# Key preparation moved into the first expert stage, a PSUM ring of four banks and two-part value sums in attention

**Profile.** One profiled execution on the slowest core, in us unless ns is written; L12 is line 12 of the kernel. 1 busy time (PEld: TensorE's weight loads), 2 busy tenths in 40 slices (PEclk: granted clock), 3 DMA queues, 4 the chain that ended last, 5 costly groups with the idle time before them and its releaser, 6 DMA issues.

```text
span 800.2 us, 10489 instructions
## 1 busy us (share of the span) xinstructions
PE 666.8 (83%) x3468; PEld 434.4 (54%) x3469; DVE 532.6 (67%) x904; ACT 341.0 (43%) x457; POOL 171.6 (21%) x115
## 2 busy tenths in 40 slices
PE   6557777676799999949799999998607999999982
PEld 4122222236588888844344444434506888888871
DVE  5989999959956556554666776632385556655635
ACT  4524444455333334205145545453114665565530
POOL 0726566639400000000000000000003222222200
PEclk9578899987799999978679999999758999999996
DMA  5000000020011111030000000003705811111104
GB/s 138 0 0 0 0 0 0 1 65 14 27 41 39 39 39 52 1 100 6 0 1 2 1 1 2 2 1 123 256 1 196 296 33 39 33 39 33 33 14 165
DMA packets 29910, 36.65 MB, mean 46 GB/s; under 512 B 4470, under 2 KB 26224, under 8 KB 29872
## 3 DMA queue, kind: packets, MB, share of 16 engines
q1 hardware_dynamic: 26008, 30.12, 11.4%
q0 software_dynamic: 2208, 6.03, 2.4%
q10 hardware_dynamic: 1664, 0.11, 0.2%
HBM read 31.14 MB, written 5.11 MB: 45 GB/s over the span
## 4 chain that ended last, share of the span: by engine, by line
PE 67%; DVE 18%; issue 7%; POOL 5%; ACT 1%; DMA 1%; DVEq 0%; SPq 0%; POOLq 0%; ACTq 0%
PE ps L721 11%; PE ps L1565 10%; PE ps L1550 8%; PE ps L1029 7%; PE ps L733 6%; PE ps L1005 6%; DVE arena_high L324 4%; POOL arena_high L449 4%; PE ps L1052 4%; PE ps L1559 2%; PE ps L993 2%; DVE xn L180 1%; PE ps L1063 1%; PE ps L1114 1%; DVE arena L272 1%
## 5 line engine op out<-in xcount | busy, mean ns | idle before, releaser
L1179 DVE TENSOR_REDUCE arena<-ps 128x2 f32<-128x512 f32 x128 | 82.6, 687 | 47.8 <-PE ps L1005 47.7
L721 PE MATMUL ps<-xr,gu_r 128*128 128x512 f32 x384 | 95.1, 405 | 6.9 <-DVE gu_r L647 3.8
L1138 ACT ACTIVATE arena_high<-ps 128x1024 f32<-128x1024 f32 x64 | 65.5, 1024 | 82.7 <-PE ps L1036 79.6
L1005 PE MATMUL ps<-arena 32*128 32x512 f32 x256 | 97.6, 707 | 3.2 <-DVE arena L1179 3.2
L1655 DVE TENSOR_TENSOR up_r<-arena,up_r 128x1024 fp32r<-128x1024 f32 x46 | 56.3, 1225 | 65.1 <-ACT up_r L1607 65.1
L395 PE MATMUL ps<-arena_high,ident 128*128 128x512 f32 x128 | 68.0, 657 | 31.2 <-POOL arena_high L449 31.2
L185 POOL TENSOR_TENSOR rstd<-vareps,minushalf 128x8 f32<-128x8 f32 x4 | 6.6, 1659 | 395.0 <-DVE vareps L175 395.0
L1565 PE MATMUL ps<-arena,arena_high 128*128 x368 | 85.0, 385 | 1.9 <-ACT arena_high L1617 1.9
L721 PEld LDWEIGHTS ps<-xr,gu_r 128*128 128x128 f32 x384 | 74.1, 196 | 22.9 <-DVE gu_r L647 3.9
L449 POOL TENSOR_TENSOR arena_high<-arena_high,arena 128x1024 f32<-128x1024 f32 x32 | 74.6, 2350 | 49.1 <-ACT arena L501 19.1
L1029 PE MATMUL ps<-arena 32*128 32x512 f32 x256 | 77.9, 672 | 0.5 <-DVE arena L1197 0.5
(11 more groups left out here) (274 smaller groups left out, 1063.0 us busy)
## 6 DMA issues: line engine op xcount, KB each, us to landing
arena<-in_L_ffn_w SPq DMA_DIRECT2D x16, 1024.0 KB, 7.9
arena<-in_L_ffn_Wg SPq DMA_DIRECT2D x8, 256.0 KB, 3.0
arena<-in_L_ffn_Wu SPq DMA_DIRECT2D x8, 256.0 KB, 3.8
arena<-in_L_ffn_Wd SPq DMA_DIRECT2D x8, 256.0 KB, 2.8
X<-in_x SPq DMA_DIRECT2D x1, 1024.0 KB, 8.2
xn_d<-xn SPq DMA_DIRECT2D x1, 1024.0 KB, 4.4
xn<-y_d SPq DMA_DIRECT2D x2, 512.0 KB, 4.3
xnT<-y_d SPq DMA_DIRECT2D x2, 512.0 KB, 6.8
```

The lines of the kernel that those rows point to most:

```text
L721: mm = nc.tensor.matmul(ps[:, 2 * f + g, :], gu_r[:, slot, wp, g, c, f * P:(f + 1) * P], xr[:, xp, c, th * 512:(th + 1) * 512], start=(c = ...
L1005: nc.tensor.matmul(ps[:, ring_bank(n), :], group(qT, r)[:, un, q0:q0 + P], group(km, r)[:, un, b, 2 * jp:2 * jp + 2, :].rearrange("p j k - ...
L1138: nc.scalar.activation(probs[:, o % 2, kc, half, :, :, :].rearrange("p r j q -> p (r j q)"), ps[:, 2 * (p % 2):2 * (p % 2) + 2, :].rearran ...
L1179: v.tensor_reduce(out, ps[:, ring_bank(n), :].rearrange("p (j k) -> p j k", j=2), AX.X, ALU.max, negate=True).then_inc(T["ring"], 1)
```

**Starting point.**

| what | us |
|---|---|
| median of three runs | 803.45 |
| the profiled execution's own time | 801.98 |
| its span | 800.2 |
| PE busy | 666.8 (83%) |
| DVE busy | 532.6 (67%) |
| ACT busy | 341.0 (43%) |
| GpSimd (POOL) busy | 171.6 (21%) |
| ACT, one 128x512 tile read from PSUM (L759) | 0.60 mean |
| chain that ended last: PE, DVE, POOL | 67%, 18%, 5% |

**Reference program.**

```python
x = x + tanh(g_xattn[0]) * ssm(ctx, layernorm(x))          # 16 scans
x = x + tanh(g_ffn[0])   * experts_all(layernorm(x))       # golden-zone gate, 8 experts
x = x + tanh(g_xattn[1]) * attention(layernorm(x), ctx, pos, pos)
x = x + tanh(g_ffn[1])   * experts_top2(layernorm(x))
# attention:
q = rope((x @ Wq).reshape(b, n, 32, 8), pos); k, v = split(ctx @ Wkv); k = rope(k, pos)
w = softmax(einsum('bqhd,bkhd->bhqk', q, k) / sqrt(8))
attn = einsum('bhqk,bkhd->bqhd', w, v).reshape(b, n, 256) @ Wout + bout
# gate of the first experts:
fb = exp(-abs(sigmoid(x @ Wr / temperature) - 1/e) / 0.3); _, top2 = top_k(fb, 2)
```

**Patch.** GpSimd starts with the angles and takes the first layer norm's root after them; the swapped weights move behind the point at which the recurrence is ready to start (`S["far"]`). The keys wait for the third down-projection of the first experts (`M["dn"]`) and no longer for the end of the recurrence only. VectorE drops the eight copies into `before_all` and reads `before` by a broadcast view. In attention the ring has the banks 4, 5, 6 and 0, and the scores have the three banks 1 to 3 in place of four, one semaphore step and one exponential of 512 columns for each bank. `PV` is split into its two halves of the keys, and the first half runs one step earlier, at the end of a step. ScalarE copies the finished sums between the second and third exponential of a step.

```diff
@@ -510,7 +510,6 @@
 
         pair_gt = sb("pair_gt", [P, NT, EXPERTS * EXPERTS])
         pair_eq = sb("pair_eq", [P, NT, EXPERTS * EXPERTS])
-        before_all = sb("before_all", [P, NT, EXPERTS * EXPERTS])
         rank = sb("rank", [P, NT, EXPERTS])
         per_tile = sb("per_tile", [P, 4, NT])
         comb = sb("comb", [P, NT, EXPERTS])
@@ -536,7 +535,8 @@
                 link(v.tensor_tensor(gt, other, own, ALU.is_gt))
                 link(v.tensor_tensor(eq, other, own, ALU.is_equal))
             dve.wait_ge(dve_order, step_count[0])
-            then(dve, v.tensor_tensor(pair_eq[:, :, :], pair_eq[:, :, :], before_all[:, :, :], ALU.mult))
+            lower_no = before[:, :, :].rearrange("p e j -> p (e j)").unsqueeze(1).to_broadcast([P, NT, EXPERTS * EXPERTS])
+            then(dve, v.tensor_tensor(pair_eq[:, :, :], pair_eq[:, :, :], lower_no, ALU.mult))
             then(dve, v.tensor_tensor(pair_gt[:, :, :], pair_gt[:, :, :], pair_eq[:, :, :], ALU.add))
             then(dve, v.tensor_reduce(rank[:, :, :], pair_gt[:, :, :].rearrange("p t (e j) -> p t e j", e=EXPERTS),
                                       AX.X, ALU.add))
@@ -588,8 +588,6 @@
             dve.wait_ge(ld_before, 16)
             then(dve, v.reciprocal(temp[:, :], temp[:, :]))
             v.tensor_scalar(halfrt[:, :], temp[:, :], 0.5, None, ALU.mult).then_inc(M["ready"], 1)
-            for t in range(NT):
-                link(v.tensor_copy(before_all[:, t, :], before[:, :, :].rearrange("p e j -> p (e j)")))
             dve.sem_inc(M["h"], 2)
             split_x_dve(dve)
             low_dve(dve, 0, 0)
@@ -924,6 +922,8 @@
             pool.wait_ge(T["red"], 6)
             g.tensor_scalar(sin[:, :], sin[:, :], 3.1415925, -3.1415925, ALU.min, ALU.max).then_inc(T["red"], 1)
 
+        def swaps_pool(pool):
+            g = nc.gpsimd
             pool.wait_ge(T["w"], 48)
             for w, sw in ((wkv[:, 0:DM], wk_sw[:, :]), (wq.rearrange("p k n -> p (k n)"), wq_sw.rearrange("p k n -> p (k n)"))):
                 src = w.rearrange("p (n two) -> p n two", two=2)
@@ -936,7 +936,7 @@
         def keys_pool(pool):
             g = nc.gpsimd
             pool.wait_ge(T["marks"], 16)
-            pool.wait_ge(S["yT"], BATCH)
+            pool.wait_ge(M["dn"], 3)
             g.memset(m_cols.rearrange("p a b c -> p (a b c)"), 0.0).then_inc(T["mp"], 1)
             g.tensor_copy(ident_b[:, :], ident[:, :]).then_inc(T["kp"], 1)
             for s in range(2):
@@ -981,8 +981,17 @@
 
         ring = ring_places()
 
+        RING = (4, 5, 6, 0)
+
         def ring_bank(n):
-            return 4 + n % 3
+            return RING[n % len(RING)]
+
+        def ring_free(n):
+
+            return n - len(RING) + 1
+
+        def score_bank(m):
+            return 1 + m % 3
 
         def att_pe(pe):
 
@@ -999,8 +1008,10 @@
                 U, jp, qt = s // 4, (s // 2) % 2, s % 2
                 b, un = U // 2, U % 2
                 n = ring["A", s, r]
-                if n >= 3:
-                    pe.wait_ge(T["ring"], n - 2)
+                if n == 3:
+                    pe.wait_ge(T["rope"], 10)
+                if ring_free(n) > 0:
+                    pe.wait_ge(T["ring"], ring_free(n))
                 q0 = b * SEQ + qt * P
                 nc.tensor.matmul(ps[:, ring_bank(n), :], group(qT, r)[:, un, q0:q0 + P],
                                  group(km, r)[:, un, b, 2 * jp:2 * jp + 2, :].rearrange("p j k -> p (j k)"),
@@ -1020,45 +1031,43 @@
 
                 U, jp, kc = s // 4, (s // 2) % 2, s % 2
                 b, un = U // 2, U % 2
-                p = 2 * s + half
-                if p >= 2:
-                    pe.wait_ge(T["exp"], p - 1)
                 k0 = b * SEQ + kc * P
                 for i in range(2):
-                    r = 2 * (1 - half) + i
-                    nc.tensor.matmul(ps[:, 2 * (p % 2) + i, :], group(kT, r)[:, un, k0:k0 + P],
+                    r, m = 2 * (1 - half) + i, 4 * s + 2 * half + i
+                    if m >= 3:
+                        pe.wait_ge(T["exp"], m - 2)
+                    nc.tensor.matmul(ps[:, score_bank(m), :], group(kT, r)[:, un, k0:k0 + P],
                                      group(qm, r)[:, un, b, 2 * jp:2 * jp + 2, :].rearrange("p j q -> p (j q)"),
                                      start=True, stop=False, skip_group_check=True)
                 for k, r in scores:
                     A(k, r)
                 for i in range(2):
-                    r = 2 * (1 - half) + i
-                    mm = nc.tensor.matmul(ps[:, 2 * (p % 2) + i, :], group(pick, r)[:, jp, :],
-                                          group(mT, r)[:, U % 2, :, :].rearrange("p j q -> p (j q)"),
-                                          start=False, stop=True, skip_group_check=True)
-                mm.then_inc(T["B"], 1)
-
-            def PV(g):
+                    r, m = 2 * (1 - half) + i, 4 * s + 2 * half + i
+                    nc.tensor.matmul(ps[:, score_bank(m), :], group(pick, r)[:, jp, :],
+                                     group(mT, r)[:, U % 2, :, :].rearrange("p j q -> p (j q)"),
+                                     start=False, stop=True, skip_group_check=True).then_inc(T["B"], 1)
+
+            def PV(g, kc):
 
                 o, jj = g // 2, g % 2
                 U, jp = o // 2, o % 2
                 b, un = U // 2, U % 2
-                pe.wait_ge(T["exp"], 4 * o + 4)
-                if g:
+                pe.wait_ge(T["exp"], 8 * o + 4 * kc + 4)
+                if g and kc == 0:
                     pe.wait_ge(T["o"], g)
-                for kc in range(2):
-                    for r in range(4):
-                        head = 16 * un + 4 * r + 2 * jp + jj
-                        mm = nc.tensor.matmul(ps[32 * r:32 * r + HD + 1, 7, 0:256], v9[:, 2 * b + kc, head, :],
-                                              probs[:, o % 2, kc, 1 - r // 2, r % 2, jj, :], start=(kc == 0), stop=(kc == 1),
-                                              skip_group_check=True)
-                mm.then_inc(T["pv"], 1)
+                for r in range(4):
+                    head = 16 * un + 4 * r + 2 * jp + jj
+                    mm = nc.tensor.matmul(ps[32 * r:32 * r + HD + 1, 7, 0:256], v9[:, 2 * b + kc, head, :],
+                                          probs[:, o % 2, kc, 1 - r // 2, r % 2, jj, :], start=(kc == 0), stop=(kc == 1),
+                                          skip_group_check=True)
+                if kc == 1:
+                    mm.then_inc(T["pv"], 1)
 
             def outputs(g):
 
                 n = ring["O", g]
                 pe.wait_ge(T["o"], g + 1)
-                pe.wait_ge(T["ring"], n - 2)
+                pe.wait_ge(T["ring"], ring_free(n))
                 for qt in range(2):
                     mm = nc.tensor.transpose(ps[:, ring_bank(n), qt * P:(qt + 1) * P],
                                              o_rows[:, g % 2, qt * P:(qt + 1) * P], ident[:, :])
@@ -1088,15 +1097,19 @@
                 early, late = halves(s)
                 B(s, 0, early)
                 if s >= 2:
-                    PV(s - 2)
+                    PV(s - 2, 1)
                 if s % 4 == 3 and U + 1 < UNITS:
                     max_rows(U + 1)
                 B(s, 1, late)
                 if s >= 3:
                     outputs(s - 3)
-            for g in range(STEPS - 2, STEPS):
-                PV(g)
-                outputs(g - 1)
+                if s >= 1:
+                    PV(s - 1, 0)
+            PV(STEPS - 2, 1)
+            PV(STEPS - 1, 0)
+            outputs(STEPS - 3)
+            PV(STEPS - 1, 1)
+            outputs(STEPS - 2)
             outputs(STEPS - 1)
 
             pe.wait_ge(T["bout"], 16)
@@ -1130,16 +1143,16 @@
 
             for s in range(STEPS):
                 o, kc = s // 2, s % 2
-                for half in range(2):
-                    p = 2 * s + half
-                    act.wait_ge(T["B"], p + 1)
-                    if o >= 2:
-                        act.wait_ge(T["pv"], 2 * o - 2)
-                    nc.scalar.activation(probs[:, o % 2, kc, half, :, :, :].rearrange("p r j q -> p (r j q)"),
-                                         ps[:, 2 * (p % 2):2 * (p % 2) + 2, :].rearrange("p a b -> p (a b)"), ACT.Exp,
+                if o >= 2:
+                    act.wait_ge(T["pv"], 2 * o - 2)
+                for k in range(4):
+                    m = 4 * s + k
+                    if k == 2 and s >= 2:
+                        rows_out_act(act, s - 2)
+                    act.wait_ge(T["B"], m + 1)
+                    nc.scalar.activation(probs[:, o % 2, kc, k // 2, k % 2, :, :].rearrange("p j q -> p (j q)"),
+                                         ps[:, score_bank(m), :], ACT.Exp,
                                          scale=float(1.0 / np.sqrt(np.float32(HD)))).then_inc(T["exp"], 1)
-                if s >= 2:
-                    rows_out_act(act, s - 2)
             for g in range(STEPS - 2, STEPS):
```

(4 more changed lines are left out.)

**Estimate beforehand.** VectorE was taken to set the pace before the first experts, PE in the first experts and attention. From 803.45 us, less 9 (gate), plus 1 (keys), less 2 (front), less 8 (attention), came 785.4 us; range 775 to 797 us.

**Effect.** The edit saved 3.0% of the run time.

The changed kernel takes 777.26 us (median of four, 775.51 to 780.71), the kernel before 803.46 us: a ratio of 0.9698 (95% interval 0.9673 to 0.9723), 26.2 us faster. The profiled execution of the changed kernel took 780.71 us, the slowest of its four, so the two profiled spans differ by 21.3 us only.

What follows compares the result with a forecast made beforehand.

Steps and rivals of the forecast that it cites:

- The gate: Before the first experts: keys moved away and copies dropped free 14 us of VectorE time, taken as 9 us gained.
- eight small copies: In the gate before the first experts: dropping the copies into before_all gives back all 7.15 us of VectorE time.
- cut the sum: In the gate: of 14 us VectorE time, PE's projections until 184.6 us let it start only some 4 us earlier; 9 taken.
- The keys in the first experts: First experts: PE sets the pace, VectorE is about half idle; slower VectorE operations there cost 1 us.
- The front: At the front: earlier angles free one 128x1024 operation (3.27 us beside them, 1.30 without) and hit smaller ones; 2 us gained.
- the swapped weights cost nothing: At the recurrence: the swapped weights fall into GpSimd's wait for the first scan and cost nothing.
- Attention: In attention, where PE sets the pace: fourth bank's gain less 3 us for waits on exponentials, 8 us gained in all.
- The fourth bank: In attention's maxima pass: removes half to two thirds of PE's 19.4 us wait for VectorE, 10 to 13 us.
- The charge of 3 us for the exponentials: In attention: each half's second score matmul waits for the previous half's first exponential; these waits cost 3 us.
- The way to a slower kernel: In attention: three score banks stall PE 0.5 us in each of 64 halves, 32 us lost, about 813 us; slower: chance 0.05.

**Why the prediction was right, and where its steps missed.**

The time predicted was 785 us, 775 to 797; it came to 777.26 us. The main cause is GpSimd's work moved out of VectorE's way. In the traces the gate of the first experts shrank by 15.0 us (41.15 to 26.17) and the stretch before the recurrence by 5.1 us (22.09 to 16.95), while the first experts grew by 4.3 us: 15.8 of the 21.3 us between the two profiled spans. With the keys alone put back beside the gate it took 40.69 us again. Attention gave 7.2 us, the recurrence 2.0 and the statistics after it 0.4; 0.7 us was lost at the start and 3.3 us in the gate of the second experts, where the granted clock differed. That the time lies in the range is in part luck, as errors of both signs met: gate and front gave 9.1 us more than forecast, the first experts and the second gate took 6.6 us more.

- The gate, predicted at 9 us gained: right in direction, 6 us too small. I took 7.15 us of VectorE's time to belong to eight small copies that the change drops. That step failed: with the copies alone put back the kernel took 776.86 us, no longer than without, and the eight took 0.90 us in all; with the keys back and the copies gone, the gate was 0.5 us shorter than before. The copies had been held up beside GpSimd, as had the normalisation (9.76 to 2.67 us), the low part of the rows (5.29 us with the keys alone put back, 2.36 without) and the small gate operations (1.03 to 0.20 us each). I then cut the sum, letting the gate start only some 4 us earlier because PE's key and value projection stands ahead of the transposes. That failed too: the low part of the normalised rows starts 7.1 us after the first normalised tile, in place of 17.0, so 9.9 us earlier. VectorE had been busy all the way to it; now it waits 4.16 us there for ScalarE. The other 5.1 us came from the operations behind it, close to the 5 us that the 9 left for them.
- The keys in the first experts, predicted to cost 1 us: 4.3 us by the two traces, 4.5 by the run with the keys put back. VectorE was half idle there, but one of its operations (the low part of the hidden rows) feeds PE directly; it took 3.45 instead of 1.22 us, and PE stood, for 2.4 and 0.3 us. The down-projection after the longer stop ran at a mean granted clock of 0.63 and took 4.62 instead of 3.04 us. Half idle on average is not slack on the path.
- The front, predicted at 2 us: 5.1 us by the two traces, 4.6 by the run with the old order. I priced one slowed operation of a chain in which four were slow; their excess adds up to 5.0 us. That the swapped weights cost nothing in the recurrence held: it took 119.16 us with them and 119.63 with the old order.
- Attention, predicted at 8 us: 7.2 us by the traces before and after, 7.7 by the run with the old attention (13.2 by the medians). The sum came out, its terms did not. The fourth bank was to remove 10 to 13 us of PE's waits for VectorE to empty the ring. These waits, matmuls and weight loads together, fell from 22.6 to 9.5 us, but they were down to 14.0 us already with a ring of three and all else changed. In time the bank was worth more than the 4.5 us that are left: attention took 192.94 us without it and 184.45 with it. The charge of 3 us for the exponentials was too small as a wait (PE's weight loads waited 15.1 us) and too vague as a cost: in the middle, at full clock, four steps take 17.15 us instead of 18.60, but the last steps, which make no maxima, take 4.27 us each instead of 3.90. They take 4.27 us with the ring of three and with the value sums in one piece as well, so what these kernels share, three score banks and exponentials of 512 columns, costs this; that it is the exponential's round trip over three banks is likely, but no run separates the two. The traces also show less of the gain than full clock would: the first four steps took 22.9 us at a mean granted clock of 0.67, against 18.9 us at 0.76 before; with the keys put back, the same attention code took 16.8 us for them at 1.00.
- The way to a slower kernel, with PE standing for half a microsecond in each of 64 halves, would have lost 32 us; it did not come. PE's weight loads waited 15.1 us for exponentials in all of attention. The value sums in two parts did not shorten that wait: in one piece it was 15.4 us, and four steps took 17.42 us in place of 17.15.

The Trainium skill, page "SBUF — State Buffer", section "Who interferes with whom", says that a VectorE operation contends with GpSimd when it runs in a mode that uses two ports, or when it has two SBUF inputs while the GpSimd operation reads SBUF: whichever is issued first holds the shared port pair for its whole length, and the other waits. The traces agree: one normalised tile took up to 2.49 us beside GpSimd operations of 2.4 us and 0.41 us alone, and a pair of operations with one input in PSUM kept its 1.27 us beside the same work.

What stays open is how the medians divide: undoing the keys, the copies, attention and the front one by one costs 8.1, 0, 13.2 and 8.6 us, 30 us together against 26, with spreads of up to 11 us within a kernel. The stages of the traces divide better: 10.0 us for the keys (14.5 less 4.5), nothing for the copies, 7.7 for attention and 4.6 for the front, 22.3 us against the 21.3 us between the two profiled spans.

**What to carry to other kernels.**

A small VectorE operation with a large mean time beside a busy GpSimd can show GpSimd's time, as the copies did here: compare it with the same line, or one of its shape, in a stretch where GpSimd is idle, before giving its row as the price of dropping it. When GpSimd's work is moved, look for the stretch where VectorE's two-input operations don't feed the engine on the path, since a half-idle VectorE still held PE up when the slowed operation was the one PE waits for. When a PSUM bank passes from one ring to another, count the wait that comes up in the second ring, and judge by the time of a step, since the waits alone did not add up to it.

**What the runs showed of the hardware.**

A copy of 64 elements in each partition took 0.89 us beside GpSimd (7.15 us for eight) and 0.11 us without (0.90 us for eight): eight times as long, with the same data.

The granted clock of PE at the head of attention differed between executions of the same attention code. Windows of the changed kernel and then of the one with the keys early again (us, then busy time of PE, PEld, DVE, ACT and POOL with instructions, granted clock, DMA share, GB/s); the latter is 10.1 us further back in time, so its rows match in PE's work with those one window earlier:

```profile
360.00:370.00 10.00, 7.83 (x26) 3.58 (x26) 6.60 (x11) 2.26 (x5) 0.00 (x0) 0.86 0.00 0
370.00:380.00 10.00, 7.13 (x30) 2.34 (x26) 6.21 (x14) 1.03 (x3) 0.00 (x0) 0.50 0.00 0
380.00:390.00 10.00, 9.62 (x36) 3.53 (x40) 4.53 (x8) 2.98 (x6) 0.00 (x0) 0.50 0.01 2
390.00:400.00 10.00, 10.00 (x78) 3.11 (x70) 5.93 (x14) 4.58 (x11) 0.00 (x0) 0.77 0.00 0
```

```profile
370.00:380.00 10.00, 7.83 (x26) 3.21 (x24) 7.73 (x13) 2.56 (x4) 0.00 (x0) 0.88 0.00 0
380.00:390.00 10.00, 7.13 (x35) 2.72 (x34) 5.62 (x13) 1.08 (x2) 0.00 (x0) 0.60 0.01 2
390.00:400.00 10.00, 9.41 (x77) 3.20 (x73) 7.83 (x14) 5.69 (x11) 0.00 (x0) 1.00 0.00 0
```

After PE had been busy for 7.83 and then 7.13 of 10 us in both, the second went back to 2.4 GHz (1.00) sooner, while the first stayed at 1.2 GHz (0.50) for all of the next 10 us. By these rows the clock stood at 1.2 GHz for some 27 us in the first and some 10 us in the second. Attention up to its output took 176.9 us there against 184.5, and the gate of the second experts 35.8 against 38.7 us. Four executions of the second kernel took 780.2, 780.4, 790.3 and 791.2 us, at mean granted clocks of 0.916, 0.916, 0.896 and 0.897; that the two pairs are these two courses of the clock is likely, but only one of them was profiled.
